# Newton steps of a reciprocal square root on VectorE instead of GpSimd, in a gated cross-attention block

## The diff under test

The Newton steps go from GpSimd to VectorE. A step has three operations instead of four: r * (half_ms * r * r - 1.5) has the other sign, three steps give the sign of q and k both negative, and their product is the same. On VectorE the three steps stand between the layer norm of the new pair and the copy of qT, and `qk_norm`, which stood behind the third feed-forward event of the slot, now follows the copy of qT.

```
# VectorE, new
+            def newton(s, n):
+                dve.wait_ge(S["seeded"] if n == 0 else S["newton"], s.done() if n == 0 else s.part(n, NEWTON))
+                v.tensor_tensor(nt[:, :], half_ms[:, :], rqk[:, :], ALU.mult).then_inc(S["nt1"], 1)
+                dve.wait_ge(S["nt1"], s.part(n + 1, NEWTON))
+                v.tensor_tensor(nt[:, :], nt[:, :], rqk[:, :], ALU.mult).then_inc(S["nt2"], 1)
+                dve.wait_ge(S["nt2"], s.part(n + 1, NEWTON))
+                v.scalar_tensor_tensor(out=rqk[:, :], in0=nt[:, :], scalar=-1.5, in1=rqk[:, :],
+                                       op0=ALU.add, op1=ALU.mult).then_inc(S["newton"], 1)
...
# VectorE, emit
                 run(guess, s.back(1))
                 run(first_norm, s)
+                run(newton, s.back(1), 0)
+                run(newton, s.back(1), 1)
+                run(newton, s.back(1), 2)
                 run(take_q, s.back(2))
+                run(qk_norm, s.back(1))
                 ffn_event(s.back(2), 0)
                 run(inverses, s.back(3))
...
                 ffn_event(s.back(2), 2)
-                run(qk_norm, s.back(1))
                 run(q_high, s.back(1))
                 run(q_low, s.back(1))
...
# GpSimd, taken out
-            def newton(s, n):
-                if n == 0:
-                    pool.wait_ge(S["seeded"], s.done())
-                else:
-                    pool.wait_ge(S["newton"], s.part(n, NEWTON))
-                g.tensor_tensor(nt[:, :], half_ms[:, :], rqk[:, :], ALU.mult).then_inc(S["nt1"], 1)
-                pool.wait_ge(S["nt1"], s.part(n + 1, NEWTON))
-                g.tensor_tensor(nt[:, :], nt[:, :], rqk[:, :], ALU.mult).then_inc(S["nt2"], 1)
-                pool.wait_ge(S["nt2"], s.part(n + 1, NEWTON))
-                g.tensor_tensor(nt[:, :], one_and_half[:, 0:1].broadcast_to([P, 2 * HEADS]), nt[:, :],
-                                ALU.subtract).then_inc(S["nt3"], 1)
-                pool.wait_ge(S["nt3"], s.part(n + 1, NEWTON))
-                g.tensor_tensor(rqk[:, :], rqk[:, :], nt[:, :], ALU.mult).then_inc(S["newton"], 1)
...
# GpSimd, emit
                 run(rstd, s, ve1, rstd1, "1")
-                run(newton, s.back(1), 0)
-                run(newton, s.back(1), 1)
-                run(newton, s.back(1), 2)
                 h_rest(s.back(2), 1)
```

More of the change, by code:

```diff
@@ L140, in flamingo_block @@
         neg_half = sb("neg_half", [P, 1])
-        one_and_half = sb("one_and_half", [P, 1])
         eps = sb("eps", [P, 1])
@@ L192, in flamingo_block @@
             bn1 mv1_done ve1_done rstd1_done xn_done tr_done tT_hi_done tT_lo_done qk_done v_done
-            sq_done ss_done half_ms_done seeded newton nt1 nt2 nt3 norm_done hi_q hi_k lo_q lo_k qT_tr kT_tr qT_done kT_done
+            sq_done ss_done half_ms_done seeded newton nt1 nt2 norm_done hi_q hi_k lo_q lo_k qT_tr kT_tr qT_done kT_done
             v_taken s_done p_done pv_done oT_done o_done rinv_done attn_done x1_done bn2 mv2_done ve2_done rstd2_done yn_done
@@ L551, in _ @@
             last.then_inc(S["parity_made"], 1)
-            v.memset(one_and_half[:, :], 1.5)
             v.memset(neg_half[:, :], -0.5).then_inc(S["const_made"], 1)
```

## The computation

```
def rmsnorm(t):                      # over the 8 elements of a head
    return t * rsqrt(mean(t * t) + 1e-6)
q = layernorm(x) @ Wq.T              # 32 heads of 8
k, v = context @ Wk.T, context @ Wv.T  (interleaved per head)
q, k = rmsnorm(q), rmsnorm(k)
attn = softmax(q @ k.T * 8 ** -0.5) @ v
x = x + tanh(g_xattn) * attn
y = layernorm(x)
x = x + tanh(g_ffn) * ((silu(y @ w_gate.T) * (y @ w_up.T)) @ w_down.T)
```

## Baseline

| | |
|---|---|
| time, median of 3 runs | 574.38 us (574.15 to 574.6) |
| profiled execution: its time, and its span | 574.37 us, 572.4 us |
| TensorE matmul (PE) busy | 505.4 us, 88% |
| VectorE (DVE) busy | 356.2 us, 62% |
| ScalarE (ACT) busy | 331.7 us, 58% |
| GpSimd (POOL) busy | 304.3 us, 53% |
| mean granted TensorE clock | 0.967 |

### One profiled run, no edit

The page is one execution under the profiler, slowest core; times in us unless marked ns, Lnnn a source line. Parts: engine busy times, 40 slices in busy tenths (PEclk is TensorE's granted clock), DMA queues, the critical chain, the costliest instruction groups (busy, mean ns, idle before and its releaser), DMA issues.

```text
span 572.4 us, 15391 instructions
## 1 busy us (share of the span) xinstructions
PE 505.4 (88%) x6016; PEld 432.3 (76%) x6016; DVE 356.2 (62%) x819; ACT 331.7 (58%) x618; POOL 304.3 (53%) x617
## 2 busy tenths in 40 slices
PE   0676667999999999999999999999999999998987
PEld 0565556777987788777987788778987798778867
DVE  4477666677577665767576756677567656653431
ACT  2387666766466765676467656767566746661230
POOL 1455555666466664676366654667366645632240
PEclk9977777999999999999999999999999999998999
DMA  6031010000010000100010001000010001000101
GB/s 202 0 113 56 21 28 29 2 20 21 19 57 20 21 20 33 31 17 19 21 56 19 21 19 58 21 3 18 21 56 21 19 20 39 2 2 0 38 0 38
DMA packets 15711, 17.46 MB, mean 31 GB/s; under 512 B 1568, under 2 KB 14880, under 8 KB 15648
## 3 DMA queue, kind: packets, MB, share of 16 engines
q1 hardware_dynamic: 11424, 12.33, 7.2%
q10 hardware_dynamic: 4224, 4.19, 2.1%
HBM read 12.32 MB, written 4.19 MB: 29 GB/s over the span
## 4 chain that ended last, share of the span: by engine, by line
PE 40%; DVE 21%; ACT 21%; issue 11%; POOL 5%; SPq 1%; DMA 1%; ACTq 0%; DVEq 0%
PE bank L266 13%; PE bank L268 11%; PE bank L267 11%; ACT kT L482 8%; DVE hb L685 5%; ACT vz L457 4%; DVE hb L680 3%; ACT hb L500 3%; PE bank L344 2%; DVE qk L607 2%; PE bank L329 2%; ACT h_hi L504 2%; DVE yn L655 2%; ACT oT L489 2%; DVE tT_lo L586 2%
## 5 line engine op out<-in xcount | busy, mean ns | idle before, releaser
L777 POOL TENSOR_TENSOR h_lo<-hb,h_hi 128x512 fp32r<-128x512 f32 x64 | 82.3, 1286 | 83.7 <-ACT h_hi L504 83.7
L266 PE MATMUL bank<-yT_hi,wup_hi 128*128 128x512 f32 x256 | 105.9, 414 | 0.0
L268 PE MATMUL bank<-yT_hi,wup_lo 128*128 128x512 f32 x256 | 101.0, 395 | 0.0
L267 PE MATMUL bank<-yT_lo,wup_hi 128*128 128x512 f32 x256 | 100.8, 394 | 0.0
L680 DVE SCALAR_TENSOR_TENSOR hb<-hb,bank 128x512 f32<-128x512 f32 x64 | 43.9, 686 | 63.2 <-ACT hb L500 63.2
L443 ACT ACTIVATE p<-bank 128x512 f32<-128x512 f32 x128 | 69.7, 601 | 18.0 <-PE bank L329 16.5
L266 PE MATMUL bank<-wdn_hi,h_hi 128*128 128x256 f32 x256 | 75.9, 296 | 4.8 <-issue 4.8
L266 PE MATMUL bank<-wqkv_hi,tT_hi 128*128 128x256 f32 x192 | 64.1, 334 | 14.6 <-DVE yT_lo L661 9.1
L268 PE MATMUL bank<-wdn_hi,h_lo 128*128 128x256 f32 x256 | 72.6, 284 | 0.0
L267 PE MATMUL bank<-wdn_lo,h_hi 128*128 128x256 f32 x256 | 72.5, 283 | 0.0
L504 ACT ACTIVATE h_hi<-hb 128x512 fp32r<-128x512 f32 x64 | 40.3, 629 | 54.8 <-DVE hb L685 54.8
(11 more groups left out here) (76 smaller groups left out, 1089.1 us busy)
## 6 DMA issues: line engine op xcount, KB each, us to landing
xbuf<-x SPq DMA_DIRECT2D x32, 128.0 KB, 2.1
cbuf<-ctx_in SPq DMA_DIRECT2D x32, 128.0 KB, 2.2
out<-obuf ACTq DMA_DIRECT2D x8, 512.0 KB, 4.0
stage<-w_up SPq DMA_DIRECT2D x4, 512.0 KB, 5.0
stage<-w_down SPq DMA_DIRECT2D x2, 512.0 KB, 4.1
stage<-w_qkv SPq DMA_DIRECT2D x2, 384.0 KB, 3.7
gates<-g_attn SPq DMA_DIRECT2D x1, 0.5 KB, 2.9
gates<-g_ffn SPq DMA_DIRECT2D x1, 0.5 KB, 3.3
```

The costliest lines, as they stand in the source:

```text
L266: mm(o, lh, rh, start=first, stop=False)
L267: mm(o, lh, rl, start=False, stop=False)
L268: return mm(o, ll, rh, start=False, stop=last)
L777: g.tensor_tensor(h_lo[:, c, :], hb[:, c % 3, :], h_hi[:, c, :].bitcast(F32), ALU.subtract).then_inc(S["h_lo_done"], 1)
```

## Timing with the edit

New time over old: 1.0233, so slower.

The changed kernel takes 587.99 us (median of 4 runs, 583.38 to 589.72) against 574.26 us beside it: a ratio of 1.0233, 95% interval 1.0171 to 1.0295. It is slower by about 13.4 us. The profiled execution took 588.15 us, its span 586.2 us against 572.4.

The account below looks back on a forecast made before the run. It took TensorE to have almost no slack in the full slots, its first scores needing kT and qT. Sum: 574.4 + 5 (full slots) - 3 (first slots) = 576.5 us, range 570 to 582.

Parts of the forecast that it names:

- the full slots: Slots where TensorE has almost no slack: the late copy of qT loses 0.65 to 0.75 us a group, about 5 us.
- the first slots: Slots without feed-forward work, where the norm waits 7.6 us in all for GpSimd's last step; 3 us counted back.
- the late copy of qT: Nine dependent VectorE operations, 0.23 us apart, stand before the copy of qT that the first scores need: 2.07 us.
- the move of the norm: The norm's 0.7 us leaves the later, fuller part of the slot; products there wait for TensorE, so nothing counted.
- The slot put at 0.45 us: Slot at 348.56: copy ends near 351.3, output transposes through by 350.07, scores about half a microsecond behind; loss 0.45 us.
- The slot put at 0.2 us: Slot at 300 us: copy runs from about 302.4 to 303.1; scores, which started at 303.04, come about 0.2 us later.
- the two others: The other two full slots of a group of four: the copy of qT ties with kT.
- GpSimd's steps were no price: In the full slots GpSimd is off the path to the first scores; its 12 operations per pair cost nothing there.

## Looking back

### Why the prediction was wrong

Forecast was a time of 576.5 us (574.4, plus 5 for the full slots, less 3 for the first slots), slower, in a range of 570 to 582; measured were 588 us. The side was right, and the late copy of qT that it named is the largest part of the loss. The sum failed: one term had the wrong sign, the move of the norm was put at nothing, and the jumps of the loop were not in it.

**The main cause: the copy of qT stands behind nine dependent operations in VectorE's fixed order, and TensorE needs it for the first scores.** With the copy put ahead of the steps the kernel took 581.4 us (1.36% over the kernel before) instead of 588 (2.33%), a difference of 5.6 us, though these two intervals overlap slightly. With the norm in its old place, the same move of the copy took 583.7 us (1.69%) to 577.8 (0.42%), 7.3 us, and these intervals don't overlap. So 5.6 to 7.3 of the 13.4 us are the copy's place. Nine other operations put into the kernel before show the same direction: 626 us ahead of the copy, 593 us behind it. In the trace TensorE waits 24.4 us for qT, and for kT, which it awaited before, 1.0 instead of 14.3 us.

**The full slots: nearly right.** The prediction had 9 x 0.23 = 2.07 us of delay and a loss of 0.65 to 0.75 us a group of four slots, about 5 us in all. The operations start 0.26 us apart, and the delay measured 2.21 us. A group without a jump took 64.51 us against 63.43, 1.08 us more. The slot put at 0.45 us loses 0.86 (its scores wait 1.04 us for qT, against 0.18 us for kT). The forecast's own figures had more for it: a copy that ends near 351.3, and scores half a microsecond behind 350.07, are 0.7 us. The slot put at 0.2 us loses 0.3, and the two others nothing, as forecast. Up to the scores of the last slot the full slots without jumps add 5.5 us. That GpSimd's steps were no price there was right: with only the steps moved, a group takes 63.36 us.

**The first slots: the wrong sign.** The prediction counted 3 us back in the slots that have no feed-forward work yet, because the norm no longer waits for GpSimd's last step (7.6 us in all). That wait went, and yet by the first scores of the ninth slot the changed kernel is 3.3 us behind. The step that failed took the end of the wait of one engine for a gain of the chain, without asking what else the new order holds up. With the steps on VectorE but copy and norm in their old order the norm's wait is gone as well, and at the same place that kernel is ahead by 0.3 us and not by 3: the wait was hardly a price. In the changed kernel the copy is late in the first slots too: TensorE waits 2.0 to 2.1 us a slot for qT, where it had waited 0.9 to 1.6 us for kT, and from the scores of the fourth slot to those of the eighth a slot takes 13.93 us on average instead of 13.51. Of the 3.3 us, 1.7 arise in one slot, the step into the full ones (16.15 us between first scores instead of 14.43); there the granted clock was 0.88 in the changed kernel and 1.00 in the kernel before, and with the copy or the norm alone put back that slot took 14.7 us at 1.00. So this part may be the clock's; no run separates it.

**The move of the norm: counted as nothing, worth 3.7 to 5.4 us.** Putting the norm back alone took 2.33% to 1.69% (3.7 us; the two intervals overlap), and with the copy in time 1.36% to 0.42% (5.4 us; they don't). The prediction looked only at the stretch that the norm left, where the products wait for TensorE, and not at what an earlier norm sets going. In the full slots the early norm costs 0.45 us a group (63.81 against 63.36 us), seen only where the copy is on time: GpSimd's subtraction for k moves onto VectorE's `yn` (the output of the second layer norm), which grows from 672 to 901 ns on average, and yT_lo, made from it, which TensorE awaits at the end of the slot, comes later by it. That one brings about the other was read from the trace and not tried by itself. In the first slots, with the copy on time, TensorE waits 8.8 us in all for `yn` with the norm early and 6.9 with the norm in its old place; by the first scores of the ninth slot the early norm is 2.0 us behind the other.

**The jumps of the loop: not in the sum, about 2.5 us.** VectorE's part of the loop's body, a turn of eight slots, has 272 executed instructions in the trace instead of 200 (nine more a slot). At the two jumps back VectorE then stands still for 2.73 and 2.33 us with no wait that the profile shows; before, its first operation follows at once. With the norm and the copy back in their old order this part is left: 577.8 us, 0.42% (0.20 to 0.64%) over the kernel before, with full groups at 63.36 us against 63.43 and the two slots behind a jump 1.6 us longer each time. That it is the number of instructions, not what they do, is shown by nine fills per slot of 0.06 us each in the kernel before, also 272 in the body: VectorE stood still for 3.47 and 3.40 us at the jumps, and the kernel took 581.4 us, 1.12% more, while a full group kept its length (63.53 us). Where between 200 and 272 it sets in was not tried. The packets of the instruction queue go along: 11 before, 20 with the change, 23 with the fills. The Trainium skill (Runtime: NRT & Kernel Launch, Instruction fetch mechanics) says that a taken branch whose target is not in the engine's small instruction window must have it fetched before it goes on; the trace agrees, with 2.3 to 3.5 us of standing time per jump for VectorE, though the fetch itself cannot be seen in it.

Taken back in one order the shares are 5.6 (copy), then 5.4 (norm), then 2.4 us (what stays, 0.42%); in the other 3.7 (norm), then 7.3 (copy), then 2.4. Either way the sum is 13.4 us. In the first order copy and norm are level within the noise of the times; in the profiled executions, up to the last scores, the same moves bring 6.0 (copy) and 3.4 us (norm) in the one order, 2.4 (norm) and 7.0 (copy) in the other, so that the copy's place is the largest part both ways. The stretches (full slots 5.5, first slots 3.3, jumps 3.4, end 1.6 us of the profiled 13.8) divide the same loss another way and are not to be added to these shares.

**The end of the profiled run, and what is left open.** 1.6 us of the profiled difference arise behind the last scores, where nothing was changed. TensorE stands idle for 2.85 us ahead of its last products in both kernels, and then works at a granted clock of 1.00 (2.4 GHz throughout) in the last 15.4 us of the kernel before, and at a mean of 0.90, so partly at 1.2 GHz, in the last 17.2 us of the changed one. The two stretches (length, busy time of PE, PEld, DVE, ACT and POOL, then the granted clock, DMA share and GB/s), of the kernel before and of the changed one:

```profile
557.00:572.40 15.40, 11.62 (x96) 11.43 (x96) 1.94 (x4) 0.00 (x0) 0.00 (x0) 1.00 0.10 35
```

```profile
569.00:586.20 17.20, 12.96 (x96) 12.78 (x96) 1.94 (x4) 0.00 (x0) 0.18 (x1) 0.90 0.09 31
```

The other traces show that this goes with the clock and not with the edit. From the last first scores to the end, in the kernel before, in the changed one, and in the changed one with the copy ahead of the steps:

```profile
506.48:572.40 65.92, 57.41 (x422) 50.29 (x422) 23.87 (x46) 15.89 (x29) 15.58 (x15) 0.97 0.05 17
518.71:586.20 67.49, 58.78 (x422) 51.47 (x422) 23.89 (x46) 15.89 (x29) 15.56 (x15) 0.95 0.05 16
512.73:577.30 64.57, 55.87 (x422) 48.56 (x422) 23.87 (x46) 15.89 (x29) 15.54 (x15) 1.00 0.05 17
```

With only the steps moved the stretch is as long as in the changed kernel (67.49 us, 0.95), and with the norm alone put back as in the kernel before (66.06 us, 0.97). Why the clock falls in one of them and not in another stays open.

How the first slots' loss divides exactly between copy and norm stays open too. At the first scores of the ninth slot the kernel is 3.3 us behind with the change, 1.7 with the copy put ahead, 0.9 with the norm put back, and 0.3 ahead with both. But the kernel before with the nine fills is 1.2 us ahead there, so that differences of about a microsecond are not told apart in single executions.

### What to carry to other kernels

Before work moves into an engine's idle time, ask which later instruction of that engine's fixed order another engine awaits, and put the work behind it: with the nine operations of some 2.2 us behind the copy and the norm in its old place the kernel lost 2.8 us in all, and ahead of the copy 5.6 to 7.3 us more. When an operation is moved ahead, follow what it releases: the earlier norm, worth 3.7 to 5.4 us, let GpSimd's work start on top of a VectorE operation on whose result TensorE waits. In a hardware loop count the instructions of each engine's body as well as their time, and look at the first operation behind the jump for idle time that nothing releases.

### What the runs showed that was not expected

- Small operations on VectorE take longer beside GpSimd's: a dependent 128x64 operation takes 223 to 226 ns on VectorE with GpSimd idle, and mostly 350 to 364 ns with GpSimd at its own Newton steps. GpSimd's steps don't get longer by it (293 to 353 ns beside them, 294 to 366 ns in the kernel before). The Trainium skill (SBUF — State Buffer, Who interferes with whom) says that a VectorE instruction with two inputs in SBUF contends with a GpSimd instruction that reads SBUF; these operations have two such inputs, and the trace agrees. So leaving the old version of the work running while the new one is tried overstates the new one's price: the nine operations behind the copy of qT cost 18 us beside GpSimd's steps, and 2.8 us (577.84 against 575.08) in their place.
- Nine fills of 59 ns each per slot, 0.5 us in an idle time of more than 2 us, cost 6.4 us over the run. In the trace the loss stands at the loop's two jumps back: the two slots behind a jump grew by 4.0 and 2.5 us.
